# Attention with heads of 32: another order of score, weighing, sum and reciprocal operations

## The diff under test

In each step the two score tiles are no longer issued together behind the second flat product: one follows the first flat product, one the second. The weighing of the step before moves from the end of the step to between the third and the fourth flat product; in step 5 it stands between the second and the third. The four sums of a unit move from steps 6, 7, 1 and 3 to steps 5 (ahead of the weighing), 7, 0 and 2. The four reciprocals on VectorE move from steps 4 and 5 to steps 3 and 4. Nothing of the computation changes.

```diff
@@ tensor engine
                     for j in range(HPG):
                         if n < UNITS:
                             weights(n, k, j)
-                        if j == 1 and ahead < UNITS:
-                            scores(ahead, t)
-                            scores(ahead, t + 1)
+                        if j < 2 and ahead < UNITS:
+                            scores(ahead, t + j)
+                        if j == 1 and k == 5 and n < UNITS:
+                            sum_up(n, 0)
+                        if j == (1 if k == 5 else 2):
+                            if k and n < UNITS:
+                                weigh(n, k - 1)
+                            if k == 0 and n:
+                                weigh(n - 1, STEPS - 1)
                     if k == 4 and n + 1 < UNITS:
                         turn_shift(n + 1)
-                    if k:
-                        if n < UNITS:
-                            weigh(n, k - 1)
-                    elif n:
-                        weigh(n - 1, STEPS - 1)
-                    if n < UNITS and k >= 6:
-                        sum_up(n, k - 6)
-                    if n and k in (1, 3):
+                    if k == 7 and n < UNITS:
+                        sum_up(n, 1)
+                    if n and k in (0, 2):
                         sum_up(n - 1, k // 2 + 2)
@@ vector engine
                     if ahead < UNITS:
                         maxima(ahead, t)
-                    if n and k in (4, 5):
-                        reciprocal(n - 1, 2 * (k - 4))
+                    if n and k in (3, 4):
+                        reciprocal(n - 1, 2 * (k - 3))
                     if ahead < UNITS:
                         maxima(ahead, t + 1)
-                    if n and k in (4, 5):
-                        reciprocal(n - 1, 2 * (k - 4) + 1)
+                    if n and k in (3, 4):
+                        reciprocal(n - 1, 2 * (k - 3) + 1)
```

## The computation

```python
scores = jnp.einsum('bhqd,bhkd->bhqk', q, k) * 32 ** -0.5   # masked keys left out
attn = softmax(scores)
out = jnp.einsum('bhqk,bhkd->bhqd', attn, v)
```

## Where the time went without the edit

| what | value |
|---|---|
| time, median of 3 (lowest to highest) | 5040.48 us (5037.9 to 5046.06) |
| time of the profiled execution | 5037.15 us |
| span of the profiled execution | 5035.1 us |
| busy PE / PEld / DVE / ACT / POOL | 87% / 55% / 60% / 47% / 40% |
| exponentials, ACT L711 | x1024, 649.2 us, 685 ns each |
| extremes, DVE L730 | x512, 607.0 us, 1215 ns each |
| pairs, POOL L642 | x512, 642.0 us, 1287 ns each |
| flat products, PE L574 | x1024, first at 592.6 us, last at 2233.5 us |

### Its profile

One profiled execution on the slowest core, in us unless ns is written; L12 is line 12 of the kernel. 1 busy time (PEld: TensorE's weight loads), 2 busy tenths in 40 slices (PEclk: granted clock), 3 DMA queues, 4 the chain that ended last, 5 costly groups with the idle time before them and its releaser, 6 DMA issues. The chain is left out here.

```text
span 5035.1 us, 74797 instructions
## 1 busy us (share of the span) xinstructions
PE 4376.1 (87%) x27888; PEld 2763.1 (55%) x27888; DVE 3002.3 (60%) x4464; ACT 2387.2 (47%) x3710; POOL 2012.6 (40%) x1783
## 2 busy tenths in 40 slices
PE   8997799978997799968998899999997488798977
PEld 7886444426886444427886677777776233333332
DVE  2113477734554477734542788888885557666672
ACT  2112377752222377752223788888885122323222
POOL 1112477764443477764434100000002356656562
PEclk9998799999998799989999899999998688898988
DMA  5442333312321433322322211111011210010101
GB/s 209 161 155 103 115 92 100 101 60 83 99 86 68 120 93 96 95 76 71 101 84 97 77 28 49 32 53 32 26 30 60 86 42 34 26 67 26 59 34 50
DMA packets 213693, 387.09 MB, mean 77 GB/s; under 512 B 34720, under 2 KB 78624, under 8 KB 205888
## 3 DMA queue, kind: packets, MB, share of 16 engines
q1 hardware_dynamic: 213312, 381.88, 23.6%
HBM read 278.99 MB, written 102.76 MB: 76 GB/s over the span
## 5 line engine op out<-in xcount | busy, mean ns | idle before, releaser
L730 DVE CUSTOM_DVE_ANT_0 at_unused<-at_score,at_mask 128x1024 f32<-128x1024 f32 x512 | 607.0, 1215 | 294.9 <-PE at_score L556 237.7
L711 ACT ACTIVATE at_probs_t<-at_flat,at_key_bias 128x512 f32<-128x512 f32 x1024 | 649.2, 685 | 266.9 <-PE at_flat L574 256.2
L642 POOL TENSOR_TENSOR at_pair<-at_probs_t 128x512 f32<-128x512 f32 x512 | 642.0, 1287 | 163.1 <-ACT at_probs_t L711 152.5
L1037 DVE CUSTOM_DVE_ANT_0 at_probs<-at_score,at_mask 128x1024 f32<-128x1024 f32 x512 | 617.5, 1220 | 106.4 <-PE at_score L888 80.5
L903 PE MATMUL at_half<-at_ident,at_probs 128*128 128x128 f32 x4096 | 566.3, 282 | 59.2 <-issue 44.1
L996 ACT ACTIVATE at_probs<-at_probs,at_low 128x1024 f32<-128x1024 f32 x512 | 594.4, 1161 | 0.2 <-DVE at_low L1037 0.2
L903 PEld LDWEIGHTS at_half<-at_ident,at_probs 128*128 128x128 f32 x4096 | 450.4, 143 | 186.6 <-DVE at_probs_t L1027 93.8
L574 PE MATMUL at_flat<-at_q_st,at_k_st 128*128 128x512 f32 x1024 | 422.9, 454 | 31.6 <-ACT at_probs_t L711 18.0
L2214 POOL TENSOR_TENSOR mix_y<-mix_r_t,mix_state 128x512 f32<-128x512 f32 x256 | 328.6, 1288 | 252.9 <-DVE mix_state L2375 195.0
L992 ACT COPY at_probs_t<-at_half 128x512 f32<-128x512 f32 x608 | 348.5, 590 | 161.8 <-PE at_half L903 153.6
L981 POOL COPY at_v<-at_v_all 128x128 f32<-128x128 f32 x32 | 9.4, 296 | 970.6 <-PE at_head_out L918 970.6
(11 more groups left out here) (268 smaller groups left out, 8474.0 us busy)
## 6 DMA issues: line engine op xcount, KB each, us to landing
at_k_st<-spill_k SPq DMA_DIRECT2D x384, 128.0 KB, 2.6
at_q_st<-spill_q SPq DMA_DIRECT2D x576, 64.0 KB, 2.3
ff_w_fc<-in_w_fc SPq DMA_DIRECT2D x128, 256.0 KB, 2.7
ff_w_pr<-in_w_pr SPq DMA_DIRECT2D x128, 256.0 KB, 2.9
mix_w_big<-in_m_big SPq DMA_DIRECT2D x31, 1024.0 KB, 4.8
spill_k<-kv_k_hi SPq DMA_DIRECT2D x72, 256.0 KB, 2.0
spill_k<-kv_k_lo SPq DMA_DIRECT2D x72, 256.0 KB, 2.3
spill_v<-kv_v_st SPq DMA_DIRECT2D x72, 256.0 KB, 2.0
```

The lines of the kernel that those rows point to most:

```text
L642: last = pool.tensor_tensor(pair[(4 * n + kp) % 3][:, j, :], probs_t[2 * kp % 4][:, j, :], probs_t[(2 * kp + 1) % 4][:, j, :], ALU.add)
L711: act.activation(probs_t[k % 4][:, j, :], flat[j % 2][:, :], ACT.Exp, bias=key_bias[:, col:col + 1], scale=-1.0).then_inc(s_exp, 1)
L730: dve.tensor_tensor_reduce(out=unused[t % 2][:, :], in0=buffer(n, t)[:, :], in1=mask[b % 2][:, :], scale=1.0, scalar=3.0e38, op0=ALU.add, ...
L1037: dve.tensor_tensor_reduce(out=probs[t % RING][:, :], in0=score[:, t % 2, :], in1=mask[b % 2][:, t // HPG, :], scale=1.0, scalar=3.0e38, o ...
```

## Forecast, written ahead of the run

Each unit was taken as bound by VectorE's chain up to the turning, then mostly by TensorE. Chain growth of 1.8 us less 0.8 gain is 1.0 us over about 29 units: 5040 becomes 5070 us, range 5030 to 5094.

## On the chip

Change in run time: +2.6%.

| | before | after |
|---|---|---|
| time, median (lowest to highest), 5 runs each | 5041.14 us (5037.9 to 5046.06) | 5171.57 us (5168.91 to 5182.24) |
| ratio, 95% interval | | 1.0261 (1.0247 to 1.0275) |
| time and span of the profiled execution | 5037.15, 5035.1 us | 5170.0, 5167.9 us |
| busy DVE extremes L730 / L731 | 607.0 us | 608.0 us |
| busy ACT exponentials L711 / L712 | 649.2 us | 676.8 us |

The kernel became 130 us slower. The unit is the distance between two turnings of the shifts (PE L565): before (1030.91 - 707.41) / 10, after (1055.65 - 718.97) / 9. The two layers have 28 such distances, and 28 times 5.06 us is 142 us; the first of a layer changes less (in layer 1 it is 32.71 us before and 35.30 us after).

The account below looks back on a forecast made before the run.

Parts of the forecast that it names:

- The chain grows by 1.8 us and TensorE waits for nearly all of it: VectorE's chain before the turning of the shifts: two reciprocals, about 0.9 us each, lengthen it; TensorE has about 5 us of work meanwhile.
- 1.8 less 0.8 is 1.0 us a unit, 29 us in all: Attention of the first two layers: chain growth less gain per unit, over about 29 units, turns 5040 into 5070 us.
- About 0.8 us a unit stays as gain: Six steps outside the chain: weighing fills 0.39 us waits, at most 2.3 us, less returning waits and a little lost.
- a little lost: TensorE's steps: a small loss, given no size, where weighing and sums no longer adjoin.
- The wait in front of step 6: TensorE waits some 0.8 us for an exponential, as step 5's third and fourth products come last, back to back.
- those in front of steps 2 and 7: TensorE waits some 0.3 us: the fourth product comes last; 1.3 us needed against about 1.0 of work between.
- The way to the other side: Fourth products' exponentials return in time, all 2.3 us gained, unit 0.5 us shorter: 5026 us; faster by over 0.2%: chance 0.17.

## Looking back

### Why the prediction named the right side and missed the size

The main cause: the two reciprocals that now run inside VectorE's chain (extremes, shifts, next extreme) make TensorE idle 2.07 us in a unit at the turning of the shifts, and behind that idle time its granted clock is half for more than 6 us. The changed kernel is 130 us slower than the one before. The forecast of 29 us was 52 us for the chain, less 23 us of gain, and nothing for the clock; putting the parts back one by one gives 38 us for the chain, 41 us lost where 23 were to be gained, and 50 us for the clock. With the reciprocals and the first two sums put back, 87 us of the 130 go (5084.94 us); with the chain left long and the wait filled with eight products that nobody reads, the clock reads 1.00 over 400 us of layer 1, where it read 0.91, and 50 us go (5123.17 us). So, in shares of the 130 us: 50 us are the halved clock, 38 us (5123.17 less 5084.94) are mostly the longer chain itself, and 41 us the new order of TensorE's work and the earlier sums. The same three in the mean unit are 2.17, 1.74 and 1.15 us of 5.06 (units of 37.41, 35.24, 33.50 and 32.35 us). The split is by one order of putting back, and the effects are not independent. The clock still halves in some units of the kernel with the reciprocals put back. Its units without that take 33.04 us, so at full clock the long chain costs 2.20 us a unit (35.24 less 33.04) and the new order with the sums 0.69 us (33.04 less 32.35); the other 0.46 us of the last share is again halved clock.

The chain's price is not that of the reciprocals alone. With them put back, the two small shift operations of the chain take 0.37 us together; in the changed kernel they take 2.43 us, and in the kernel before 2.18 us. The reciprocals add 1.74 us of their own, and behind them the shift operations fall into the time of GpSimd's additions. That is mostly why the chain is 7.56 us in the changed kernel and 4.20 us with the reciprocals put back.

Point by point:

- "The chain grows by 1.8 us and TensorE waits for nearly all of it": it grew by 1.87 us, and the wait at the turning grew from 0.47 to 2.07 us. The step is right, its size in part by luck: the reciprocals make some 1.6 us of the growth, and the rest is a shift operation that takes 1.22 us where it took 0.95, which the prediction did not have.
- "1.8 less 0.8 is 1.0 us a unit, 29 us in all": this sum failed. It took the wait as time lost once and put the clock at nothing; that term is the largest, 50 us. TensorE's clock read 1.00 over 400 us of layer 1 in the kernel before, with waits of 0.47 us at the turnings, and 0.50 in the 6 us behind the wait of 2.07 us, where a sum took 1.94 us and not 1.07. The Trainium skill tells of this in TensorE: Matmul & The Clock Gate, section "HAM oscillation — how this bites in real kernels": a wait in every pass of a loop lets the array fall back to half rate, and each pass starts slow. The trace agrees: 1.2 GHz (0.50) behind the wait, 2.4 GHz (1.00) before it. The waits told of there are of about 3 to 5 us, for DMA; here 2.07 us were enough.
- "About 0.8 us a unit stays as gain" by putting the weighing where the third and fourth flat products waited 0.39 us: mis-sized, and of the wrong sign. The new order of scores and weighing alone cost 51 us (5086.45 against 5035.67 us). A unit at full clock is 1.05 us longer in that kernel (33.40 for 32.35 us); the rest is halved clock in some units. The wait did go, but the step with a sum takes 4.24 us in both orders, since a flat product alone between the long ones costs 0.33 to 0.43 us where it is 0.24 us between scores, and a weighing with a flat product behind it 0.99 us, where it was 0.88 us with a sum behind it. The prediction saw "a little lost" there; in such a step it was all of it.
- A term was left out beside that: the weighing issued in step 4 moved from behind the turning, where it covered ScalarE's copies of the shifts, to in front of it. In the two kernels with the new order and a short chain, TensorE then waits mostly 1.1 to 1.5 us for the copies, where it waited 0.35 us.
- The wait in front of step 6, forecast at 0.8 us, was 0.55 us in the changed kernel, and those in front of steps 2 and 7, forecast at 0.3 us, were 0.24 us (in front of step 2 from one start to the next 0.71 us and not 0.47). Right in kind.
- The sums were not counted: sum 3 used to run beside the chain, for nothing. Two sums moved out of there alone, in the old order, cost 20 us (5063.26 us). In the new order no such cost is seen: the order alone cost 51 us, the order with these two sums moved 41 us.
- The way to the other side (all 2.3 us of exponential waits gained, 5026 us) did not happen.

### What to carry to other kernels

Where VectorE's chain ends a wait of the matmul engine, an operation put into it is paid nearly in full (here 1.87 us of chain became 1.60 us of wait), and once more if the clock then halves: read the granted clock in the stretch behind the wait, not only the wait. It also moves the operations behind it, which can then meet another engine's work: compare their durations before and after. Work that fills another engine's latency is free only where it stands; before moving it, ask what it covered. A wait removed by interleaving short products with long ones is worth only what is left after the longer distances between the starts of unlike products, so compare whole steps, start to start.

### What the runs showed of the hardware that was not expected

- A wait of about 1.3 us sometimes halves the clock and sometimes not: in the kernel with two sums moved, the waits of 1.32 and 1.35 us at two turnings were followed by a weighing of 1.06 and of 1.87 us. Over both layers of that kernel the clock fell behind 9 of 28 waits of 1.32 to 1.40 us. The waits of 2.07 us at the turnings of the changed kernel were followed by half clock, for more than 6 us. In the kernel with the old order and early reciprocals it fell behind all 26 waits of 2.13 to 2.17 us, mostly for 3.4 us.
- How long the two shift operations take, 128x16 values each on VectorE, hangs on what GpSimd does beside them. With the new order and the reciprocals put back they took 0.18 and 0.19 us, and GpSimd ran nothing then (from 741.69 to 743.13 us). In the kernel before they took 0.96 and 1.22 us, in the changed kernel 1.22 and 1.21 us, during GpSimd's additions, which start 1.28 us apart there. An operation that starts in an addition ends with it: from 735.92 us in the kernel before the first addition ends at 737.20, and the shift operation at 737.24; from 714.30 in the changed kernel 715.58 and 715.63. With the old order and early reciprocals the first operation started 0.09 us before the end of an addition (709.19 to 710.47) and took its short 0.18 us. In layer 1 each of these kernels shows the same in every unit that was looked at (12 to 14 of them). The lines of the timelines, in this order:

```profile
742.42 0.18 DVE L735 TENSOR_SCALAR at_shift<-at_low 128x16 fp32r<-128x16 f32 x1
742.63 0.19 DVE L737 SCALAR_TENSOR_TENSOR at_shift<-at_low,at_shift 128x16 fp32r<-128x16 f32 x1
```

```profile
740.65 1.04 POOL L634 TENSOR_SCALAR at_mask<-at_mask_u 128x1024 f32<-128x1024 uint8 x1
743.13 5.01 POOL L641 TENSOR_TENSOR at_pair<-at_probs_t 128x512 f32<-128x512 f32 x4 [1.43 <-ACT at_probs_t L710]
```

```profile
735.92 5.01 POOL L642 TENSOR_TENSOR at_pair<-at_probs_t 128x512 f32<-128x512 f32 x4 [1.41 <-ACT at_probs_t L711]
...
736.28 0.96 DVE L736 TENSOR_SCALAR at_shift<-at_low 128x16 fp32r<-128x16 f32 x1
...
737.27 1.22 DVE L738 SCALAR_TENSOR_TENSOR at_shift<-at_low,at_shift 128x16 fp32r<-128x16 f32 x1
```

```profile
714.30 4.98 POOL L643 TENSOR_TENSOR at_pair<-at_probs_t 128x512 f32<-128x512 f32 x4 [2.54 <-ACT at_probs_t L712]
```

```profile
709.19 3.76 POOL L642 TENSOR_TENSOR at_pair<-at_probs_t 128x512 f32<-128x512 f32 x3 [2.50 <-ACT at_probs_t L711]
```

  The Trainium skill, in SBUF — State Buffer, section "Who interferes with whom", says that GpSimd shares one pair of ports with VectorE, and that whichever of the two starts an instruction on that pair first holds it to the end of the instruction, while the other waits. The traces agree with it: short beside an idle GpSimd, and ending with its addition otherwise. Which of VectorE's operations use that pair was not tested here.
